# Moving score matmuls, two products, the residual buffers and the last unit's cut in a fused attention and gated-projection kernel

**Trace summary.** The page is one execution under the profiler, slowest core; times in us unless marked ns, Lnnn a source line. Parts: engine busy times, 40 slices in busy tenths (PEclk is TensorE's granted clock), DMA queues, the critical chain, the costliest instruction groups (busy, mean ns, idle before and its releaser), DMA issues.

```text
span 1053.7 us, 14503 instructions; the slowest of 8 cores (1048.1 to 1053.7 us)
## 1 busy us (share of the span) xinstructions
PE 1013.3 (96%) x4816; PEld 456.3 (43%) x4816; DVE 764.0 (73%) x802; ACT 351.1 (33%) x389; POOL 103.4 (10%) x163
## 2 busy tenths in 40 slices
PE   3897998999999999999999999999999999999997
PEld 1442343444444444444444444444444444444443
DVE  5657247868788878777977788785775677577676
ACT  3642343443225323432342243234323422421200
POOL 2010000110110100111101101110111011100100
PEclk9998999999999999999999999999999999999999
DMA  9623256775547555644655485544444354532398
GB/s 241 181 39 83 31 103 130 180 171 122 124 100 167 135 112 121 158 101 100 141 121 123 99 185 120 113 100 101 100 100 100 82 120 105 114 74 48 62 301 276
DMA packets 44503, 131.30 MB, mean 125 GB/s; under 512 B 6416, under 2 KB 6544, under 8 KB 44432
## 3 DMA queue, kind: packets, MB, share of 16 engines
q0 software_dynamic: 21888, 54.54, 31.7%
q1 hardware_dynamic: 22544, 75.85, 22.6%
HBM read 117.52 MB, written 8.65 MB: 120 GB/s over the span
## 4 chain that ended last, share of the span: by engine, by line
PE 91%; DMA 4%; DVE 2%; issue 1%; SPq 0%; ACT 0%; POOL 0%; DVEq 0%; ACTq 0%; POOLq 0%
PE slot L396 37%; PE slot L378 37%; PE slot L357 11%; PE slot L505 5%; DMA ring<-w 2%; DMA abuf<-scr 1%; PE slot L367 1%; DMA xt<-x 1%; DMA scr<-Aw 0%; DVE P2q L778 0%; PE slot L345 0%; POOL ring L970 0%; DVE prod L742 0%; DVE T1q L782 0%; DVE Tx L724 0%
## 5 line engine op out<-in xcount | busy, mean ns | idle before, releaser
L378 PE MATMUL slot<-xnT,ring 128*128 128x512 bf16 x1792 | 405.1, 379 | 0.0
L378 PEld LDWEIGHTS slot<-xnT,ring 128*128 128x128 bf16 x1792 | 175.3, 98 | 211.4
L863 DVE SCALAR_TENSOR_TENSOR mask<-slot,bd,Mx 128x1024 uint16<-128x1024 f32 x96 | 123.0, 1281 | 113.5 <-PE slot L378 113.4
L396 PE MATMUL slot<-Tx,comb 128*128 128x512 bf16 x768 | 174.9, 379 | 0.0
L357 PE MATMUL slot<-xnT,ring 128*128 128x512 bf16 x576 | 136.3, 388 | 9.6 <-DVE xnT L711 8.1
L878 DVE COPY_PREDICATED Fg<-mask,Cb 128x1024 bf16<-128x1024 uint16 x112 | 134.0, 1221 | 4.5 <-DVE Cb L832 4.5
L396 PE MATMUL slot<-xnT,ring 128*128 128x512 bf16 x512 | 115.7, 379 | 0.4 <-ACT vA L563 0.4
L396 PEld LDWEIGHTS slot<-Tx,comb 128*128 128x128 bf16 x768 | 75.2, 98 | 90.6
L867 DVE SCALAR_TENSOR_TENSOR Mx<-slot,bd,Mx 128x1024 f32<-128x1024 f32 x80 | 102.7, 1283 | 8.7 <-DVE mask L863 0.5
L970 POOL DMA_DIRECT2D ring<-w x96 | 52.1, 552 | 568.8 <-PE slot L396 394.6
L357 PEld LDWEIGHTS slot<-xnT,ring 128*128 128x128 bf16 x576 | 54.4, 99 | 78.5 <-issue 22.1
(11 more groups left out here) (74 smaller groups left out, 739.7 us busy)
## 6 DMA issues: line engine op xcount, KB each, us to landing
stage<-stage SPq DMA_DIRECT2D x56, 512.0 KB, 3.5
stage<-ws POOLq DMA_DIRECT2D x56, 512.0 KB, 6.4
ring<-w POOLq DMA_DIRECT2D x96, 256.0 KB, 5.1
abuf<-scr SPq DMA_DIRECT2D x64, 256.0 KB, 4.9
xt<-x SPq DMA_DIRECT2D x16, 512.0 KB, 9.4
stage<-xf SPq DMA_DIRECT2D x16, 512.0 KB, 6.8
out<-Tx SPq DMA_DIRECT2D x16, 512.0 KB, 5.5
stage<-ws SPq DMA_DIRECT2D x8, 512.0 KB, 4.0
```

Of the source, the lines that this page charges most:

```text
L378: mm = e.matmul(ps[:, q * 512:(q + 1) * 512], difference(d)[:, k, :], xnT[:, k, tok:tok + 512], start=(k == 0), stop=(k == KC - 1))
L396: mm = e.matmul(ps[:, q * 512:(q + 1) * 512], stat[:, k, :], mov[:, k, q * 512:(q + 1) * 512], start=(first and k == 0), stop=(k == KH - 1 ...
L863: e.scalar_tensor_tensor(out=mask[:, h, :], in0=ps[:], scalar=bd[:, col:col + 1], in1=Mx[:, h, :], op0=ALU.add, op1=ALU.is_gt).then_inc(ma ...
```

**Old kernel.**

| what | value |
|---|---|
| time, median of 2 runs | 1056.93 us (1055.67 to 1058.19) |
| the profiled execution's own time | 1055.25 us |
| span of its slowest core (3) | 1053.7 us; the other cores 1048.1 to 1052.4 |
| TensorE matmul busy | 1013.3 us (96%) |
| VectorE / ScalarE busy | 764.0 us (73%) / 351.1 us (33%) |
| TensorE waits for VectorE's products (L367 <- L742) | 9.8 us in 2 waits on core 3; 6.8 us in 3 waits on core 1 |
| an undisturbed unit of 8 matmuls (L357) | 1.90 us alone, 1.73 us apart in a row |
| projection (L505), 256 matmuls | 55.27 us from 992.65, the end of the chain on TensorE |

**Task.**

```python
xn = layernorm(x)                                  # x: (4, 4096, 1024)
q, k, v = split(xn @ Wqkv.T + bqkv)                # 16 heads of 64; attention over the axis of 4
attn = softmax(mask + 64**-0.5 * q.k)              # 4 x 4 scores per batch position and head
s = (attn @ v) @ Wproj.T + bproj
logits = (xn @ sel_w.T + sel_b)                    # 8 choices for each of 1024 outputs
pick = one_hot(argmax(logits))
g = silu(sum_n pick[n] * (xn @ comp_w[n].T + comp_b[n]))
out = x + s * g
```

**Change tried.** Scores 0 to 7 are asked for from the fifth unit of block 2 on instead of the second, scores 8 to 11 in block 3 behind every other unit instead of at the end of block 2. Later scores stay. Products 16 and 17 stand between the head (maximum, difference) and the tail (sum, reciprocal, weights) of the first softmax. The buffers for x in the projection are five instead of three, two of them in `abuf`. The last projection unit signals, is gated, summed and stored in two halves.

```diff
     def load_residual(e, u):
-
-        if u < 3:
+        if u < 2:
+            e.wait_ge(p2_ok, 32)
+        elif u < 5:
             e.wait_ge(diff_ok, 56)
         else:
-            e.wait_ge(out_ok, u - 2)
-        e.dma_start(out=stage[:, u % 3, :],
-                    in_=xf_h[u // 2, :, (u % 2) * 1024:(u % 2) * 1024 + 1024]).then_inc(xr_in[u % 3], 16)
+            e.wait_ge(out_ok, u - 4)
+        e.dma_start(out=residual(u),
+                    in_=xf_h[u // 2, :, (u % 2) * 1024:(u % 2) * 1024 + 1024]).then_inc(xr_in[u % 5], 16)
...
     def store_unit(e, u):
-        e.wait_ge(out_ok, u + 1)
...
+        for q in range(2 if u == 15 else 1):
+            part = slice(q * 512, q * 512 + 512) if u == 15 else slice(0, 1024)
+            tok = (u % 2) * 1024
+            e.wait_ge(out_ok, u + 1 + q)
...
# in tensor_program, blocks 2 to 7
-                    if c == 2 and 1 <= at <= 8:
-                        score_matmuls(at - 1)
-                    elif c > 2 and at == 0:
+                    if c == 2 and at >= 4:
+                        score_matmuls(at - 4)
+                    elif c == 3 and at < 8 and at % 2:
+                        score_matmuls(8 + at // 2)
+                    elif c > 3 and at == 0:
                         score_matmuls(4 * c - 1)
-                    if at >= 9:
+                    if c > 2 and at >= 9:
                         score_matmuls(4 * c + at - 9)
...
# in vector_program
         for j in range(8, 16):
             products(j)
         softmax_head(0)
+        products(16)
+        products(17)
         softmax_tail(0)
-        for j in range(16, 20):
-            products(j)
+        products(18)
+        products(19)
...
# epilogue: for u == 15 the two operations run once for each half
+            for q in range(2 if u == 15 else 1):
+                part = slice(q * 512, q * 512 + 512) if u == 15 else slice(0, 1024)
+                e.wait_ge(proj_pe, u + 1 + q)
...
```

More of the change, by code:

```diff
@@ L218, in build_program @@
     silu_ok = sem("silu_ok")
-    xr_in = [sem(f"xr_in{i}") for i in range(3)]
+    xr_in = [sem(f"xr_in{i}") for i in range(5)]
     proj_pe = sem("proj_pe")
@@ L278, in store_weights, with residual @@
         e.wait_ge(scr_in, 64 * (s + 1))
+    def residual(u):
+        return abuf[:, u % 5, :].bitcast(F32) if u % 5 < 2 else stage[:, u % 5 - 2, :]
     def load_residual(e, u):
-        if u < 3:
+        if u < 2:
+            e.wait_ge(p2_ok, 32)
+        elif u < 5:
             e.wait_ge(diff_ok, 56)
         else:
-            e.wait_ge(out_ok, u - 2)
-        e.dma_start(out=stage[:, u % 3, :],
-                    in_=xf_h[u // 2, :, (u % 2) * 1024:(u % 2) * 1024 + 1024]).then_inc(xr_in[u % 3], 16)
+            e.wait_ge(out_ok, u - 4)
+        e.dma_start(out=residual(u),
+                    in_=xf_h[u // 2, :, (u % 2) * 1024:(u % 2) * 1024 + 1024]).then_inc(xr_in[u % 5], 16)
     def store_unit(e, u):
-        e.wait_ge(out_ok, u + 1)
-        e.dma_start(out=out_h[u // 2, :, (u % 2) * 1024:(u % 2) * 1024 + 1024],
-                    in_=outs[:, u % 4, :]).then_inc(o_done[u % 4], 16)
+        for q in range(2 if u == 15 else 1):
+            part = slice(q * 512, q * 512 + 512) if u == 15 else slice(0, 1024)
+            tok = (u % 2) * 1024
+            e.wait_ge(out_ok, u + 1 + q)
+            e.dma_start(out=out_h[u // 2, :, tok + part.start:tok + part.stop],
+                        in_=outs[:, u % 4, part]).then_inc(o_done[u % 4], 16)
     def sync_program(e):
@@ L328, in sync_program @@
             load_residual(e, u)
[L329 to L332, removed]
+            if u >= 4:
+                store_unit(e, u - 4)
+        for u in range(12, 16):
+            store_unit(e, u)
         for i in range(4):
-            e.wait_ge(o_done[i], 64)
+            e.wait_ge(o_done[i], 80 if i == 3 else 64)
     def tensor_program(e):
@@ L506, in proj_matmuls @@
                                   attnT[:, k, tok:tok + 512], start=(k == 0), stop=(k == KC - 1))
-            mm.then_inc(proj_pe, 1)
+                if q or u == 15:
+                    mm.then_inc(proj_pe, 1)
         e.wait_ge(const_ok, 7)
@@ L885, in epilogue @@
             e.wait_ge(silu_ok, u + 1)
[L886 to L894, removed]
+            for q in range(2 if u == 15 else 1):
+                part = slice(q * 512, q * 512 + 512) if u == 15 else slice(0, 1024)
+                e.wait_ge(proj_pe, u + 1 + q)
+                e.scalar_tensor_tensor(out=outs[:, u % 4, part], in0=slot[u % 4][:, part],
+                                       scalar=bt[:, COL_PROJ + oc:COL_PROJ + oc + 1],
+                                       in1=Fg[:, oc, h * 1024 + part.start:h * 1024 + part.stop],
+                                       op0=ALU.add, op1=ALU.mult).then_inc(gate_ok, 1)
+                e.wait_ge(gate_ok, u + 1 + q)
+                e.wait_ge(xr_in[u % 5], 16 * (u // 5 + 1))
+                e.tensor_tensor(out=outs[:, u % 4, part], in0=outs[:, u % 4, part],
+                                in1=residual(u)[:, part], op=ALU.add).then_inc(out_ok, 1)
         for step in range(NT + 3):
```

**Effect.** Change in run time: +0.58%.

The changed kernel takes 1062.86 us in the median, the kernel before 1056.77 us; the ratio is 1.0058 with a 95% interval of 1.0048 to 1.0068. The change costs 6.1 us.

The account below looks back on a forecast made before the run. TensorE, busy for 96% of the span, was taken to set the pace, so time moves only at its idles and the two ends. 1056.9 - 2.1 + 7.4 - 0.6 = 1061.6 us; predicted 1061.5 us, range 1057 to 1066.

Parts of the forecast that it names:

- The idle before score 8: TensorE's idle before score 8: shrinks from 5.66 to about 3.9 us, with a little less surcharge; gain about 2.1 us.
- The chain behind the softmax: First softmax tail to product 20: tail about 7.4 us later, no slack, idle of about 11.5 us.
- The sum: Whole kernel: 1056.9 - 2.1 + 7.4 - 0.6 = 1061.6 us.
- The route out named in the prediction: Spread weights' loads, 7 us later, meet fewer weight loads, land over 4 us sooner; time stays at 1057; no separate chance.
- The end: Last projection unit in halves: little saved on VectorE, perhaps half a microsecond from the smaller last store; gain about 0.6 us.
- The five buffers: Buffers for x in the projection: TensorE runs it without a gap, so they buy nothing.

**Why the prediction was right, and where its steps were off.**

The forecast was 1061.5 us with a range of 1057 to 1066; 1062.86 us was measured, against 1056.77 us before.

**The main cause.** Products 16 and 17 were put between the head and the tail of the first softmax, on an engine that works strictly in order. They need the keys of block 4, for which VectorE waits 9.87 us after it has finished the head; the tail needs only the exponential, which is there 4.8 us after the head. So the tail starts 7.3 us later, 5.0 us for the later keys and 2.3 us for the work of the two products. Behind it stand the store of the weights, their spread over the partitions, four products with the values, and then product 20, for which TensorE waits. Its idle before score 20 grew from 0 to 4.12 us on the eight cores (median 0.9) to 9.84 to 13.70 us (median 11.8). With the two products alone put back behind the tail, the kernel took 1053.92 us; with that move alone made to the kernel before, it took 1065.75 us. That the wait is the larger part of the delay is read from the traces: on core 7 the exponential ends at 136.09 and the products start at 141.22; with product 16 alone in between, the 9.87 us of waiting are still there and the tail starts only 1.1 us sooner, and with both behind the tail they start when the keys come, 2.13 us after the tail has ended. In time the split is less clear, since with product 16 alone in between the kernel took 1060.36 us, 2.5 us less than with both.

**The idle before score 8: right.** The step was a gain of about 2.1 us. Only one unit of 1.73 us was to be won, since the token sums move back by three units while score 8 moves by four. The idle went from 5.66 to 3.94 us, against a forecast of 3.9. The unit or units behind it still lose 1.7 us to the clock; with the score matmuls, 0.40 us for 0.62, about 0.4 us of the surcharge went. The later scores alone, in the kernel before, took 1055.10 us, ratio 0.9974 (0.9963 to 0.9985).

**The chain behind the softmax: right in kind, too small.** The step was "the whole 7.4 us lands on it: an idle of about 11.5 us". The tail was delayed by 7.3 us, and at least that reached TensorE. But on core 3 the idle grew by 9.35 us, from 4.12 to 13.47, and in the median of the cores by 10.9 us. The sum had no term for slower DMA work. On core 7 the last of the four small stores was issued at 148.45 and landed 7.00 us later, beside a weight load that GpSimd issued at 148.54; on core 3 before it landed in 4.88 us, though a weight load was issued at 142.80 there, before that store was. With the weight loads held out of this stretch the median idle was 8.3 us, 3.6 us less than with them: about 1.5 us in the stores, 0.4 us in the first spread and 1.5 us in the waits for the later spreads. So the loads are shown to be a part of the idle. How much of the growth is theirs isn't shown, since holding them also spares the chain a load that ran beside it before the change. The growth beyond the 7.3 us is 3.7 us where the two products alone are moved (a median idle of 12.0 us for 0.9), and 2.2 us between the changed kernel and the same kernel with the products put back (11.8 us for 2.3). Why a load beside the later stores costs more than one beside the earlier stores stays open. What the Trainium skill says in "DMA: Bandwidth & Descriptors", section "Issuing engines are not separate DMA queues", is that DMAs started by different engines run on the same 16 DMA engines and interleave; these traces agree: from the end of the softmax weights to the first spread, all issued by SyncE, it is 7.5 us in the median beside GpSimd's loads and 5.9 us without them. The route out named in the prediction, that a later spread would meet fewer weight loads and land 4 us sooner, went the other way: before the first spread the delayed chain took 7.5 us in the median, for 6.1 us before.

**The sum: right in sign, 1.4 us low.** The forecast was a loss of 4.7 us and 6.1 us was measured; the term that was too small is the idle before score 20, and the end gave a little more than assumed. On the slowest cores of the two profiled executions (core 3 before, core 7 after) the terms are about +9.4 us before score 20, -1.7 us before score 8 and -1.0 us at the end, +6.7 us together. A clock surcharge comes on top: the two units after the long idle took 3.59 and 2.12 us for 1.90 us, and their two scores 0.62 us for 0.40, 2.35 us in sum, where core 3 before lost 1.6 us; behind score 8 0.4 us of it went. With a new idle of 1.1 us before score 24 that makes some 8.1 us, against 8.3 us between the two spans. Against these two executions the forecast would be 3.6 us low; that it is only 1.4 us low against the medians is partly luck. Being the slowest core's time, the metric sees less than the 10.9 us of the median core: in the profile before, it was set by a core with about 4 us of idle there.

**The end: right, slightly too small.** The forecast was 0.6 us; the stretch from the last matmul to the end fell from 5.8 to 4.8 us. VectorE gave 0.4 us, and the rest lies behind it, where the smaller last store stands. With the buffers and the halves alone the kernel took 1056.73 us beside 1057.67 us, ratio 0.9987 (0.9976 to 0.9999), with 0.9 us in its trace. The five buffers were forecast to give nothing; no run had them alone, and the trace shows no gap before or after that they could close.

**What to carry to other kernels.**

Before an operation is put between two others on an engine that works in order, look up when its own input arrives: if that is later than the input of the one behind it, the whole difference and its own run time are added to everything that hangs on the later one (5.0 and 2.3 us here), and here the products could not have started any sooner anyway. When a chain with DMA in it is moved in time, add a term for what it will run beside, and read it on all cores: holding the weight loads back took 3.6 us off the idle here, half as much as the delay itself, and gave most of it back in the next blocks. Where a producer and its consumer are both moved later, only the difference of the two moves is gained, one unit out of four here.

**What the hardware showed that was not expected.**

Small stores were slow and uneven: the stores of 32 KB took from 1.9 to 8.0 us each to land, over both softmaxes, all cores and all runs. From the end of the softmax weights to the first spread it was 4.0 to 4.1 us on all cores with one product in between, 5.5 to 6.2 us with the weight loads held, 5.8 to 7.0 us before and 7.0 to 9.1 us after the change. Why the first is shorter than the second, though no weight load was issued during the stores in either, stays open. The Trainium skill, "DMA: Bandwidth & Descriptors", section "Anatomy of one DMA — SWDGE (gpsimd) path", puts most of a DMA's fixed cost of about 2.0 us on the receipt of the write and warns that it can be long when the target is HBM; the shortest landings here, 1.9 us, agree with the figure, though these stores come from SyncE's queue.

The clock cost more behind the long idle. The windows of core 7 after, and of core 3 before, with the granted clock as the last column but two:

```profile
164.00:177.80 13.80, 0.40 (x2) 0.00 (x0) 11.65 (x13) 0.69 (x1) 0.00 (x0) 0.69 0.68 168
177.90:186.70 8.80, 8.79 (x36) 2.82 (x36) 5.83 (x6) 1.37 (x2) 0.53 (x1) 0.71 0.02 3
186.70:196.00 9.30, 9.30 (x47) 4.20 (x47) 6.47 (x7) 4.04 (x6) 0.53 (x1) 1.00 0.80 168
```

```profile
166.50:170.50 4.00, 0.00 (x0) 0.00 (x0) 3.72 (x5) 0.69 (x1) 0.00 (x0) 1.00 0.80 178
170.50:178.70 8.20, 8.14 (x40) 2.80 (x40) 6.04 (x6) 1.37 (x2) 0.53 (x1) 0.79 0.07 8
```

The three units and the scores behind the idle ran at a mean of 0.71, part at 1.2 GHz and part at 2.4 GHz, where before it was 0.79; after them the clock is full again. The order differs too: over the 13.80 us around the long idle the granted clock was already at a mean of 0.69, and score 20 itself took 0.62 us, while in the kernel before it was still 1.00 through the idle of 4.12 us, score 20 took 0.40 us, and the clock fell only while TensorE worked again. The Trainium skill, "TensorE: Matmul & The Clock Gate", section "What's actually happening", says that the throttled state is the default and that activity lifts it; the trace agrees, with 0.71 after 13.51 us without work. An idle of 3.94 us before score 8 cost nearly the same 1.7 us on the units behind it as one of 5.66 us, so shortening an idle doesn't give its surcharge back as long as the clock still falls.
